# Two passes a product in place of three: the third feed-forward of a four-layer block on four-byte operands

## The diff under test

The input and the hidden values are cut into two parts instead of three. The top part keeps the upper 20 bits of the float32 word (sign, exponent and 11 bits of fraction, so 12 bits with the leading one), and the second part is the rest. Both parts and the weights are float32r words of four bytes. The matmuls become 2 x 96 for gate and up and 96 for down, so 288 of 512 columns a batch. Each hidden tile is cut right after it is made instead of one group at a time. The early weight pieces are still kept in memory as bf16; ScalarE widens them to four bytes in the stage before. The four-byte weights take twice the room, so SBUF is laid out anew: the raw weight pieces come in four loads, the output weights of the next stage are loaded by GpSimd's queue near the end of this one, and buffers of the stages around move.

```diff
+        with nc.sbuf_tensor("room", [P, arena_cols + 2 * SLOT], F32) as room:
+            pass
+
+
+        W8 = TILES[2] * TILE_COLS
+        w8, x8, h8 = sb("w8", W8), sb("x8", 2 * NK * S), sb("h8", 4 * GROUPS[2][0] * S)
+        EARLY_AT = W8 + 2 * NK * S + 4 * GROUPS[2][0] * S
         arena = room[:, 0:arena_cols]
...
-        (e_w, e_lnT, e_sg0, e_sg1, e_h, e_hT0, e_hT1, e_ds, e_out) = split(
-            arena[:, :], TILES[2] * TILE_COLS // 2, 3 * NK * S // 2, S, S, 3 * S, 9 * S // 2, 9 * S // 2, D, D)
-        e_w_words = e_w[:, 0:EARLY * PIECE // 2]
-        e_w, e_lnT, e_hT0, e_hT1 = (v.bitcast(BF16) for v in (e_w, e_lnT, e_hT0, e_hT1))
-        e_sg, e_hT = (e_sg0, e_sg1), (e_hT0, e_hT1)
-        e_raw = [ring[:, i * SLOT2:(i + 1) * SLOT2] for i in range(2)]
-        e_tmp, e_bit = ring[:, 2 * SLOT2:], ring[:, 2 * SLOT - BIT_CHUNK:]
+        e_w, e_x = w8[:, :].bitcast(F32R), x8[:, :].bitcast(F32R)
+        e_xs, e_hT = t3(e_x, 2), split(h8[:, :].bitcast(F32R), 6 * S, 6 * S)
+        e_words = room[:, W8 - EARLY * PIECE // 2:W8]
+        e_sg = (ctx[:, 0:S], ctx[:, S:2 * S])
+        e_h, e_top = (mw[:, 0:S], mw[:, S:2 * S]), mw[:, 2 * S:3 * S]
+        e_ds, e_out = rows_sb[2], rows_sb[1]
+        e_tmp = room[:, EARLY_AT:EARLY_AT + PIECE]
+        e_raws = [room[:, EARLY_AT + 4 * NK * S // 2 + i * PIECE:EARLY_AT + 4 * NK * S // 2 + (i + 1) * PIECE] for i in range(2)]
+        e_third = room[:, EARLY_AT + PIECE:EARLY_AT + 2 * PIECE]
+        e_raw = (e_raws[0], e_raws[1], e_third, e_raws[0])
+        e_bit = room[:, EARLY_AT + 4 * S:EARLY_AT + 4 * S + BIT_CHUNK]
 
         (a_q, a_k, a_P, a_PT, a_lnT, r_raw0, r_raw1, r_tmp0, r_tmp1, r_out0, r_out1) = split(
...
@@ -551,11 +561,13 @@
                     body(b)
 
             def ffn8(stage):
-                sp.dma_start(e_raw[0][:, 0:PIECE], ffn_d[2][:, EARLY * PIECE:(EARLY + 1) * PIECE]).then_inc(e_loaded[0], 16)
-                sp.dma_start(e_raw[1], ffn_d[2][:, 3 * SLOT2:4 * SLOT2]).then_inc(e_loaded[1], 16)
+                for i in range(TILES[2] - EARLY):
+                    if i == 2:
+                        sp.wait_ge(x_done, B * stage)
+                    if i == 3:
+                        sp.wait_ge(w_rounded, 1)
+                    sp.dma_start(e_raw[i], ffn_d[2][:, (EARLY + i) * PIECE:(EARLY + i + 1) * PIECE]).then_inc(e_loaded[i], 16)
                 sp.wait_ge(w_rounded, TILES[2] - EARLY)
-                for i in range(3):
-                    sp.wait_ge(gk_stored[i], GK_STORES[i] * 16)
                 for c in range(B):
...
-                sp.dma_start(wo3, wo_d.rearrange("(h p) n -> p h n", p=P)).then_inc(h_wo_loaded, 16)
                 batches(sp, body)
 
             def bitnet(stage):
@@ -728,6 +739,10 @@
             if stages > 3:
                 for i in range(3):
                     pool.wait_ge(gk_stored[i], GK_STORES[i] * 16)
+            if stages > 6:
+
+                pool.wait_ge(dn_done, 3 * B * 3)
+                pool.dma_start(wo3, wo_d.rearrange("(h p) n -> p h n", p=P)).then_inc(h_wo_loaded, 16)
 
 
...
+                def widen(first, last):
+
+                    for i in range(first, last):
+                        part = slice(i * PIECE, (i + 1) * PIECE)
+                        act.wait_ge(e_w_loaded, 16)
+                        nc.scalar.activation(e_w[:, part], e_words.bitcast(BF16)[:, part], ACT.Copy).then_inc(w_wide, 1)
+
...
@@ -1382,14 +1408,14 @@
             def ffn8(stage):
                 T, base, n = TILES[2], TILE_BASE[2], GROUPS[2][0]
                 w5 = e_w.rearrange("p (g c) -> p g c", g=4)
-                x_pieces = e_lnT.rearrange("p (c k s) -> p c k s", c=3, k=NK)
+                x_parts = e_x.rearrange("p (c k s) -> p c k s", c=2, k=NK)
                 pe.wait_ge(gk_taken, 2 * B * LATE)
 
                 def body(b, first, last):
                     def gate_up(g):
                         w = w5[:, g, 0:n * 2 * D].rearrange("p (u k j i) -> p u k j i", u=2, k=NK, i=P)
-                        if first and g == 0:
-                            pe.wait_ge(e_w_loaded, 16)
+                        if first:
+                            pe.wait_ge(w_wide, min(3 * (g + 1), EARLY))
...
                                 product(ps[:, 4 + 2 * (t % 2) + u, :],
-                                        [(w[:, u, k, j, :], x_pieces[:, c, k, :]) for k in range(NK) for c in range(3)]
+                                        [(w[:, u, k, j, :], x_parts[:, c, k, :]) for k in range(NK) for c in range(2)]
                                         ).then_inc(signal, 1)
 
                     def down(g):
                         w = w5[:, g, n * 2 * D:].rearrange("p (j d) -> p j d", d=D)
-                        h_pieces = e_hT[g % 2].rearrange("p (c j s) -> p c j s", c=3, j=n)
-                        pe.wait_ge(e_h_split, b * 4 + (g + 1))
+                        h_parts = e_hT[g % 2].rearrange("p (c j s) -> p c j s", c=2, j=n)
+                        pe.wait_ge(e_h_split, b * T + (g + 1) * n)
                         if g == 0:
                             pe.wait_ge(x_done, b + B * stage)
 
                         for t in ((3, 0, 1, 2) if last and g == 3 else range(NT)):
                             for j in range(n):
-                                for c in range(3):
-                                    mm = nc.tensor.matmul(ps[:, t, :], h_pieces[:, c, j, t * P:(t + 1) * P], w[:, j, :],
+                                for c in range(2):
+                                    mm = nc.tensor.matmul(ps[:, t, :], h_parts[:, c, j, t * P:(t + 1) * P], w[:, j, :],
                                                           start=(g == 0 and j == 0 and c == 0),
-                                                          stop=(g == 3 and j == n - 1 and c == 2))
+                                                          stop=(g == 3 and j == n - 1 and c == 1))
                             if g == 3:
                                 mm.then_inc(ffn_done, 1)
                         if g < 3:
...
-            def cut(pieces, x):
-
-                link(v.tensor_copy(pieces[:, 0, :], x))
-                link(v.tensor_tensor(x, x, pieces[:, 0, :], ALU.subtract))
-                link(v.tensor_copy(pieces[:, 1, :], x))
-                return v.tensor_tensor(pieces[:, 2, :], x, pieces[:, 1, :], ALU.subtract)
+            def cut(top, parts, x):
+
+                link(v.tensor_scalar(top.bitcast(I32), x.bitcast(I32), 12, 12, ALU.logical_shift_right, ALU.logical_shift_left))
+                v.tensor_copy(parts[0], top)
+                return v.tensor_tensor(parts[1], x, top, ALU.subtract)
 
             def ffn(stage, s):
                 T = TILES[s]
...
             def ffn8(stage):
                 T, base, n = TILES[2], TILE_BASE[2], GROUPS[2][0]
-                w3, h3 = e_w.rearrange("p (g c) -> p g c", g=4), t3(e_h, n)
+                w3 = e_w.rearrange("p (g c) -> p g c", g=4)
+                hT3 = [hT.rearrange("p (c j s) -> p c j s", c=2, j=n) for hT in e_hT]
+
                 def round_piece(i):
 
                     g, part = i // 3, slice(i % 3 * PIECE, (i % 3 + 1) * PIECE)
-                    raw = e_raw[0][:, 0:PIECE] if i == EARLY else e_raw[1][:, part]
-                    dve.wait_ge(e_loaded[g % 2], 16)
-                    if i >= EARLY + 2:
-                        dve.wait_ge(w_rounded, i - 1 - EARLY)
-                    round_fp8(w3[:, g, part], raw, e_tmp[:, i % 2 * PIECE:(i % 2 + 1) * PIECE]
-                              ).then_inc(w_rounded, 1)
+                    dve.wait_ge(e_loaded[i - EARLY], 16)
+                    if i == EARLY:
+                        dve.wait_ge(w_wide, EARLY)
+                    else:
+                        dve.wait_ge(w_rounded, i - EARLY)
+                    round_fp8(w3[:, g, part], e_raw[i - EARLY], e_tmp).then_inc(w_rounded, 1)
 
                 def cut_lnT(b):
                     dve.wait_ge(lnT_ready, b + (B * LNT[stage] + 1))
 
-                    cut(t3(e_lnT, 3), lnT[:, :]).then_inc(e_split, 1)
+                    cut(ln[:, :], (e_xs[:, 0, :], e_xs[:, 1, :]), lnT[:, :]).then_inc(e_split, 1)
 
...
-                            if j == 0 and not (first and g == 0):
-                                dve.wait_ge(e_h_split, b * 4 + g)
+                            if first and t == n:
+                                for i in range(3):
+                                    dve.wait_ge(gk_stored[i], GK_STORES[i] * 16)
                             dve.wait_ge(up_done, b * T + (base + t + 1))
                             dve.wait_ge(sg_ready, b * T + (base + t + 1))
-                            v.scalar_tensor_tensor(out=h3[:, j, :], in0=ps[:, 5 + 2 * (t % 2), :],
+                            h = e_h[t % 2]
+                            v.scalar_tensor_tensor(out=h, in0=ps[:, 5 + 2 * (t % 2), :],
                                                    scalar=const(("us", 2))[:, t:t + 1], in1=e_sg[t % 2],
```

(44 more changed lines are left out.)

## The program it belongs to

```python
def _quantized_matmul(x, w, scale):
    wq = w.astype(jnp.float8_e4m3fn).astype(x.dtype)
    y = jnp.einsum('bsi,io->bso', x, wq)
    return y * scale
gate = jax.nn.silu(_quantized_matmul(x, gate_w, gate_scale))
up = _quantized_matmul(x, up_w, up_scale)
fuse = gate * up
return _quantized_matmul(fuse, down_w, down_scale)
...
x = x + jnp.tanh(g_ffn[2]) * _L2_ffn_ref(_layernorm(x, axis=-1), ...)
```

## The kernel as it stood

| what | before |
|---|---|
| median of three runs | 3939.84 us |
| the profiled execution's own time | 3944.39 us |
| its span in the profile | 3942.7 us |
| TensorE (PE) busy | 3704.5 us, 94% |
| VectorE (DVE) busy | 2983.5 us, 76% |
| ScalarE (ACT) busy | 1744.1 us, 44% |
| GpSimd (POOL) busy | 635.2 us, 16% |
| mean granted TensorE clock | 0.97 |

### One profiled run, no edit

How to read it: one execution, slowest core, us unless ns; L and a number is a source line. 1 busy time by engine, 2 the same in 40 slices (tenths; PEclk the granted TensorE clock), 3 DMA queues, 4 the chain that set the end, 5 groups by cost and what they waited for, 6 DMA issues and landing times.

```text
span 3942.7 us, 41016 instructions
## 1 busy us (share of the span) xinstructions
PE 3704.5 (94%) x12786; PEld 1921.5 (49%) x12786; DVE 2983.5 (76%) x4787; ACT 1744.1 (44%) x2731; POOL 635.2 (16%) x595
## 2 busy tenths in 40 slices
PE   8899998899999988999999999999999999999797
PEld 4556565544444434444447444455455455454343
DVE  6898888797979878888898655577377376476497
ACT  6767776633332322444343111255255254254376
POOL 1323142243433100344311000000000000000000
PEclk8999999999999999999999999999999999999899
DMA  3323231524234213344425000211021111111000
GB/s 131 115 75 132 65 134 55 189 83 162 94 126 155 96 63 119 135 151 144 149 100 210 25 35 32 71 66 57 29 75 53 33 66 53 41 66 67 0 11 33
DMA packets 91724, 344.89 MB, mean 87 GB/s; under 512 B 11776, under 2 KB 20096, under 8 KB 78112
## 3 DMA queue, kind: packets, MB, share of 16 engines
q1 hardware_dynamic: 63040, 230.05, 16.2%
q0 software_dynamic: 28512, 112.74, 8.3%
HBM read 280.36 MB, written 62.39 MB: 87 GB/s over the span
## 4 chain that ended last, share of the span: by engine, by line
PE 56%; DVE 23%; issue 11%; ACT 6%; DMA 3%; POOL 0%; DVEq 0%; ACTq 0%; POOLq 0%; SPq 0%
PE ps L1143 36%; PE ps L1531 6%; PE ps L1521 3%; PE ps L1229 3%; PE ps L1414 3%; DVE room L1694 2%; PE ps L1362 2%; DVE room L1698 2%; PE ps L1216 2%; DVE room L1702 2%; DMA room<-bc_scratch 1%; DVE room L1707 1%; DMA kv_stash<-room 1%; DVE room L1752 1%; DVE stat L1658 1%
## 5 line engine op out<-in xcount | busy, mean ns | idle before, releaser
L1143 PE MATMUL ps<-room 128*128 128x512 bf16 (+2 forms) x3040 | 969.3, 477 | 50.9 <-DVE xres L2188 18.1
L1143 PE MATMUL ps<-lnT,room 128*128 128x512 f32 x2240 | 986.9, 596 | 20.7 <-DVE room L1904 12.6
L1143 PEld LDWEIGHTS ps<-lnT,room 128*128 128x128 f32 x2240 | 426.1, 191 | 565.3 <-issue 529.7
L1143 PEld LDWEIGHTS ps<-room 128*128 128x128 bf16 (+1 forms) x3040 | 421.8, 141 | 572.4 <-issue 317.8
L648 POOL TENSOR_TENSOR idle<-idle 128x1 f32<-128x1 f32 x268 | 456.3, 1703 | 1301.0 <-ACT room L829 485.2
L1362 PE MATMUL ps<-room 128*128 128x512 f32 x864 | 377.9, 595 | 7.0 <-DVE room L1855 7.0
L756 ACT ACTIVATE room<-room,small 128x511 f32<-128x511 f32 x256 | 163.6, 710 | 368.4 <-DVE room L1698 368.3
L1752 DVE TENSOR_TENSOR_SCAN room<-room 128x2048 f32<-128x2048 f32 x64 | 283.1, 4424 | 18.6 <-ACT room L819 13.3
L1698 DVE TENSOR_TENSOR_SCAN room<-room 128x2048 f32<-128x2048 f32 x64 | 283.3, 4427 | 5.3
L2148 DVE TENSOR_REDUCE stat<-ps 128x1 f32<-128x512 f32 x256 | 177.0, 691 | 134.2 <-PE ps L1143 134.2
L1362 PEld LDWEIGHTS ps<-room 128*128 128x128 f32 x864 | 164.2, 191 | 213.1 <-issue 207.6
(11 more groups left out here) (233 smaller groups left out, 4957.5 us busy)
## 6 DMA issues: line engine op xcount, KB each, us to landing
room<-in_ffn SPq DMA_DIRECT2D x16, 2048.0 KB, 10.6
room<-bc_scratch POOLq DMA_DIRECT2D x128, 256.0 KB, 3.6
room<-kv_stash SPq DMA_DIRECT2D x64, 512.0 KB, 3.2
kv_stash<-room POOLq DMA_DIRECT2D x96, 256.0 KB, 2.3
room<-stash POOLq DMA_DIRECT2D x24, 1024.0 KB, 5.2
room<-in_ffn SPq DMA_DIRECT2D x20, 1024.0 KB, 5.1
room<-in_ffn SPq DMA_DIRECT2D x12, 1536.0 KB, 7.8
room<-in_head SPq DMA_DIRECT2D x68, 256.0 KB, 3.6
```

What stands on the lines that cost most here:

```text
L1143: last = nc.tensor.matmul(out, lhsT, rhs, start=(i == 0), stop=(i == len(parts) - 1))
```

## Measured

The kernel now needs 2.5% less time.

| what | before | after |
|---|---|---|
| median | 3939.85 us (4 runs, 3939.33 to 3946.76) | 3842.55 us (4 runs, 3838.44 to 3846.20) |
| ratio to before, 95% interval | | 0.9749 (0.9737 to 0.9762) |
| the profiled execution's own time | 3944.39 us | 3838.44 us |
| its span | 3942.7 us | 3836.9 us |
| third feed-forward, first matmul to the next stage's first | 383.0 us | 280.6 us |

The kernel is 97.3 us faster by the medians; the interval of the ratio allows 94 to 104 us. The chain of waits of the changed kernel, in the last batch, has columns start, length, engine, line and count; it answers the earlier trace rows.

What follows compares the result with a forecast made beforehand. The prediction took TensorE to bound the third feed-forward, busy for 90.00 of 90 us in a middle stretch. Its terms summed as 3939.8 - 124.3 + 9 = 3825 us, range 3808 to 3848 us.

Steps and rivals of the forecast that it cites:

- the dropped third pass is the gain: Third feed-forward: two parts in place of three save 31.1 us a batch, 124.3 us in four, all on the path.
- a four-byte pass costs 0.216 us, as a two-byte one does: Third feed-forward matmuls: four-byte reading by itself does not slow a pass, so each keeps 0.216 us.
- VectorE has room in the steady batches: Third feed-forward: VectorE's cut and product take 2.1 us a tile against 5.2 us of TensorE.
- the first batch starves TensorE for 6 us more: Third feed-forward, first batch: weight rounding makes a tile hold VectorE 7.5 us against TensorE's 3.5; 6 us more idle.
- widening and batch boundaries cost 3 us: ScalarE's widening of eight pieces ahead of the stage fits mostly between its copies; with batch boundaries, 3 us more.
- The 9 us charged for all such losses: Third feed-forward: 6 us more first-batch idle and 3 us for widening and batch boundaries, added to the forecast time.
- The rival, a format that needs two passes a matmul: Third feed-forward: 0.432 us a matmul, 124.4 us a batch, about 4065 us; slower by over 0.2% had chance 0.09.

## Review

### Why the prediction was right, and where its terms were off

The prediction was 3825 us, in a range of 3808 to 3848 us; 3842.6 us came out, inside the range and 17.6 us above the point.

- **That the dropped third pass is the gain: right.** The prediction took 31.1 us a batch, 124.3 us in all, from TensorE's path. With a third pass put back and the rest of the change kept, the kernel took 3958.0 us, 115.5 us more than the changed kernel and 1.0039 times (1.0027 to 1.0051) the kernel before. The main cause of the measured 97.3 us is therefore the drop from 432 to 288 matmuls of 512 columns a batch, and nothing else in the change pays.
- **That a four-byte pass costs 0.216 us, as a two-byte one does: off, and the largest miss.** It was taken from the full float32 product of 0.863 us, which is four two-byte passes; the step from four passes of a full product to one pass of the new format is what failed. The new pass measured 0.2267 us. Over 1152 passes that is 12.5 us. With the same two parts stored in two bytes the kernel took 3827.6 us, and the pass was 0.2158 us again. The addition does not grow with the columns: with 256 columns the formats are 0.0106 us apart, with 512 columns 0.0109 us. Halving the weight columns took the load from 190 to 136 ns and did not shorten the pass. What takes the time stays open.
- **That VectorE has room in the steady batches: right.** Its work in a stretch of 90 us rose from 48.62 to 61.79 us and TensorE stayed busy for 89.90. The first two operations of the cut were put at 0.35 us each and measured 0.43; a tile costs 2.29 us in place of 2.1.
- **That the first batch starves TensorE for 6 us more: right in mechanism, too small.** With the rounding of a weight piece, a tile holds VectorE for 7.6 us (7.5 were forecast) against 3.6 us of gate and up on TensorE. The loss grew from 1.8 to 11.0 us, by 9.2 us. The sum left out the layernorm that follows straight on the last rounding (a wait of 2.56 us), and that after an idle stretch of 3.43 us the granted clock was 0.50, so that 16 matmuls took 6.48 us. With one operation in place of the four of the rounding, the first batch took 60.1 us instead of 70.85 and the kernel 3831.4 us; with the third pass put back, which gives TensorE 5.4 us a tile, the loss went too.
- **That widening and batch boundaries cost 3 us: too much.** From the first layernorm of the stage before to the first matmul of this one it is 73.11 us before and 73.66 after, 0.55 us more. From transposes to transposes a steady batch fell by 27.91 us, which is 31.1 less 288 x 0.0109 = 3.1 us, so the boundaries cost nothing. The 9 us charged for all such losses come near the measured 9.2 + 0.55 us only because the two errors cancel: 6 us were too little and 3 us too much. That is luck.
- **The rival, a format that needs two passes a matmul: did not occur.** It would have shown 0.432 us a matmul.

These terms make 124.3 - 12.5 - 9.2 - 0.55 = 102.0 us, or 3838 us from 3939.9. The median lies 4.7 us above that. Parts of the program whose instructions are the same vary by about as much: in the seven traces of the new code, with and without the edits of the experiments, the first layernorm of the stage before starts between 2064.3 and 2071.6 us. The interval of the ratio (94 to 104 us gained) holds the 102 us, so no further cause is asked for. Against ten later runs of the kernel before, with a median of 3941.8 us, the gain is 99.2 us.

The Trainium skill, in FP8 and Floating Point Precision, section TensorE Precision Notes, says that true FP32 takes four passes through the array. The trace of before agrees: 0.863 us is 4.0 times 0.2158 us. The Trainium skill, in TensorE: Matmul & The Clock Gate, section Back-to-back issue gap, gives 518 cycles as the gap of an isolated matmul of 512 columns. The two-byte matmuls here agree with that in unbroken runs of 72, with 0.2158 us at 2.4 GHz; the four-byte ones, at 0.2267 us or 544 cycles, do not, and there the measurement decides.

### What to carry to other kernels

Where TensorE bounds a stage, count the passes a product needs: a format with a longer fraction that saved one of three took the stage from 383.0 to 280.6 us, 27% less, though each pass is 5% longer and the first batch gave 9.2 us back. Price the new format by its own spacing between matmuls, since the spacing of another format of the same width can miss a fixed cost of each matmul. When the bound engine gets faster, look for the stretch where a second engine had just kept up, here the rounding between the first tiles; there the gain is given back, and the clock can fall with it.

### What the runs showed of the hardware

- A float32r matmul of 512 columns runs in one pass at 0.2267 us, 0.0109 us more than a bf16 one; at 256 columns it is 0.1198 against 0.1092 us. At these two widths the addition does not grow with the columns, and it is not in the passes of a full float32 product (0.863 us, four times 0.2158).
- The record of a load of 128 four-byte weight columns lasts 190 ns against 98 ns, and one of 64 columns 136 ns. At 512 moving columns halving the weight columns gained nothing. The record is not the price of a load: with 256 moving columns its mean is 201 ns, although a load and its matmul came every 0.1198 us.
- After 3.43 us without matmuls TensorE's granted clock was 0.50 for about 5 us, which made a short wait for VectorE cost nearly twice its length. After the waits of 1.16 and 2.56 us in the same batch it was 1.00.
